# A two-layer recurrent model: the softplus maximum and what follows it moved by one unit, expert loads ahead of C rows, the turn of sequences B first

## The chip, the cores and the metric

One core of a Trainium2 chip, with its engines TensorE (PE), VectorE (DVE), ScalarE (ACT), GpSimd (POOL) and the queue of SyncE (SP). The metric is the device time of one execution in microseconds (us), as the median of several.

## What is computed

Input: 8 sequences of 1024 tokens, 128 channels, float32. Two layers follow one another, each `x = x + s * silu(f)` on `xn = layernorm(x)`. In both `s` is a selective state space:

```
x, z  = xn @ W_in            (256 channels each)
xl    = silu(causal_conv4(x))
dt    = softplus(...xl...)   (layer 1: clipped to 1e-4 .. 10)
h_t   = exp(dt_t * A) * h_{t-1} + dt_t * B_t * xl_t      (16 states per channel)
y_t   = sum over the states of h_t * C_t
s     = (y (+ xl * D in layer 0), gated by silu(z)) @ W_out   (layer 1: layernorm before W_out)
```

`f` is in layer 0 a mixture of 16 small experts, the top 4 weighted; in layer 1 one of 8 experts for each token, with a hidden size of 512.

## The kernel before, in words

Channels lie on the 128 partitions in two halves (c = 0, 1), and time along the row. For one sequence and layer there are 2 halves x 16 states = 32 **units**; a **body** is the 32 units of one sequence in one layer. Sixteen bodies follow each other, 0 to 7 with layer 0's scans, 8 to 15 with layer 1's; body -1 is the front of the first sequence, body 16 the back of the last.

A unit k does this:
- ACT: `decay = exp(dt * A)` (L910), three units ahead.
- PE: B's row spread over the partitions into PSUM (L876, "B product"), one unit ahead, into one of two buffers.
- DVE: the inject, `b_ps = u * b_ps` (L927), and the scan (L935) that writes `hs`.
- POOL: `weighted = hs * c_sb` (L942), with the C row that SP loads three units ahead (`sp_core`).
- PE: 8 transposes that add weighted into `y_ps` (L894, "y"), two units behind.

Each engine runs its instructions in the order in which the program has them, so what is put between two units holds up the next unit if it waits. In body n the engines also do the **front** of sequence n+1, the normalization of n+2, the **back** of n-1, and the experts. The unit in which each step stands comes from tables: `FRONT` and `BACK` (a step's name, its unit and its side buffer in PSUM), the `S_...` numbers (gates, silu, softplus, u) and the `E_...` numbers (the normalization). `FRONT[0]` and `BACK[0]` serve bodies whose next sequence is in layer 0, the second ones all others. The units in `AFTER_B` are those in which PE does the front's and back's products after the B product and not ahead of it.

The steps that the change touches:
- **Softplus** of half c, begun at unit `S_SP[layer][c]`: ACT makes |v|, Exp, and two Ln; POOL adds (L980, one unit on); ACT takes an Exp of that (L658, two on); DVE takes the maximum (L821, two on; DVE does a unit's side work between the inject and the scan of the next, so it stands in the loop three on); POOL adds it into dt (L983, three on); in layer 1 DVE clips (L824, four on). Then POOL makes `u = dt * xl` (L974) at `S_U`. Half 1's u (L952) is made in unit 1 of the next body.
- **Normalization**: ACT sums and squares (L570, L575), POOL makes `nmr` (L596), ACT writes `xn` in two halves (L589), PE transposes each (`tr0`, `tr1`, L482). `x_tok`, `xn` and `sum_tok` also serve as softplus buffers.
- **bf16 split** of B (`pool_split`): POOL forms two remainders (L961, L966).
- **Layer-1 experts**: 15 blocks of 128 tokens, two units each. SP loads block i+1 (`block_x`, L354) and its expert's weights (L356) in even units, once ACT has taken block i's product (`YT`), and stores a block's output (L363). Block 0 is loaded in the last unit of the body before. In each unit the C row's issue comes first, and it waits for POOL's weighted of the unit before.

## Time and profile before

| | us |
|---|---|
| median of 3 runs | 2434.03 (2429.28 to 2434.21) |
| the profiled execution | 2437.77 |
| its span | 2436.0 |
| busy DVE | 2062.5 (85%) |
| busy PE / weight loads | 1972.3 (81%) / 1424.6 (58%) |
| busy POOL | 1667.3 (68%) |
| busy ACT | 1529.8 (63%) |
| start of body 0 | 98.8 |
| bodies 0 to 6 | 98.8 to 1061.4 |
| body 7 | 1061.4 to 1198.7 |
| bodies 8 to 14 | 1198.7 to 2269.4 |

The span runs from the first to the last instruction; the execution is 1.8 us longer. A busy share is an average over stages with different limits, so the waits of a stage are read in that stage. "A <- B" in a row of waits is idle time of A that B's end ended.

### The profile page before, as it was taken

How to read it: one execution, taken by the hardware profiler on the slowest of the kernel's cores; microseconds unless marked ns; L12 is line 12 of the kernel's file. 1: busy time of each engine (PE TensorE's matmuls, PEld its weight loads, DVE VectorE, ACT ScalarE, POOL GpSimd, SP SyncE). 2: the span in 40 equal slices, each digit the busy share in tenths (PEclk: the TensorE clock that was granted, in tenths of full speed). 3: DMA queues.
4: the chain of work that ended last, by engine and by line, in shares of the span. 5: the costliest groups of instructions: out<-in, count | busy, mean ns of one | idle time of the engine just before them, and what ended most of it. 6: DMA issues, size and time to landing. Idle time of an engine off the chain costs nothing.

```text
span 2436.0 us, 34256 instructions
## 1 busy us (share of the span) xinstructions
PE 1972.3 (81%) x10936; PEld 1424.6 (58%) x10936; DVE 2062.5 (85%) x1900; ACT 1529.8 (63%) x3026; POOL 1667.3 (68%) x804
## 2 busy tenths in 40 slices
PE   6687888878787888868698897888979879798785
PEld 3355655555564655545465675656766667566564
DVE  3398989989898989989898888888888888888894
ACT  4657574656656564656658576585766857667553
POOL 0457676766757676777867777776777766777764
PEclk8887998889898998889699898997979989799796
DMA  1344443444443443434566666666666666566662
GB/s 43 103 130 129 141 132 131 147 132 139 125 144 122 146 132 127 151 130 139 162 204 203 192 216 186 199 205 195 200 194 207 200 192 201 187 201 203 204 218 94
DMA packets 189113, 396.18 MB, mean 163 GB/s; under 512 B 20800, under 2 KB 105088, under 8 KB 188928
## 3 DMA queue, kind: packets, MB, share of 16 engines
q1 hardware_dynamic: 182880, 384.63, 49.9%
q0 software_dynamic: 4096, 8.40, 1.1%
q8 instruction: 94, 1.54, 0.3%
q10 hardware_dynamic: 1952, 0.87, 0.1%
q14 instruction: 91, 0.75, 0.1%
HBM read 370.36 MB, written 23.46 MB: 162 GB/s over the span
## 4 chain that ended last, share of the span: by engine, by line
PE 34%; issue 24%; DVE 16%; POOL 15%; ACT 7%; DMA 3%; SPq 0%; POOLq 0%; ACTq 0%; DVEq 0%
POOL weighted L942 8%; PE y_ps L894 7%; DVE hs L935 6%; DVE b_ps L927 6%; PE side_ps L494 5%; PE b_ps L876 4%; PE side_ps L391 3%; DMA block_x<-sorted_x 3%; PE side_ps L381 2%; PE side_ps L539 2%; PE side_ps L526 2%; POOL sp_t L980 1%; POOL sorted_x L434 1%; PE side_ps L547 1%; ACT decay L910 1%
## 5 line engine op out<-in xcount | busy, mean ns | idle before, releaser
L942 POOL TENSOR_TENSOR weighted<-hs,c_sb 128x1024 f32<-128x1024 f32 x512 | 1210.6, 2368 | 628.9 <-DVE hs L935 529.9
L935 DVE TENSOR_TENSOR_SCAN hs<-decay,b_ps 128x1024 f32<-128x1024 f32 x512 | 1168.8, 2283 | 22.3
L927 DVE TENSOR_TENSOR b_ps<-u,b_ps 128x1024 f32<-128x1024 f32 x512 | 620.4, 1212 | 154.3 <-PE b_ps L876 146.4
L894 PE MATMUL y_ps<-ident,weighted 128*128 128x128 f32 x4096 | 613.7, 299 | 8.6 <-POOL weighted L942 7.4
L910 ACT ACTIVATE decay<-dt,A 128x1024 f32<-128x1024 f32 x512 | 585.6, 1144 | 39.4 <-DVE hs L935 38.8
L894 PEld LDWEIGHTS y_ps<-ident,weighted 128*128 128x128 f32 x4096 | 546.0, 157 | 103.4 <-issue 36.4
L876 PE MATMUL b_ps<-parts,spread 96*128 96x512 bf16 x1024 | 342.3, 419 | 184.0 <-DVE hs L935 181.5
L876 PEld LDWEIGHTS b_ps<-parts,spread 96*128 96x128 bf16 x1024 | 88.8, 104 | 323.3 <-DVE hs L935 223.0
L494 PE MATMUL side_ps<-xnT,conv_mm 128*128 128x512 f32 x512 | 241.2, 615 | 0.8 <-ACT xl L606 0.8
L606 ACT ACTIVATE xl<-side_ps,conv_b 128x512 f32<-128x512 f32 x64 | 44.0, 688 | 187.0 <-PE side_ps L494 187.0
L494 PEld LDWEIGHTS side_ps<-xnT,conv_mm 128*128 128x128 f32 x512 | 97.4, 198 | 105.2 <-issue 99.6
L391 PE MATMUL side_ps<-block_xT,expert 128*128 128x128 f32 x960 | 144.5, 300 | 13.1 <-ACT block_y L405 13.1
L391 PEld LDWEIGHTS side_ps<-block_xT,expert 128*128 128x128 f32 x960 | 134.3, 216 | 17.2 <-ACT block_y L405 10.7
L377 PE MATMUL side_ps<-ident,block_x 128*128 128x128 f32 x120 | 37.6, 313 | 93.3 <-DMA block_x<-sorted_x 66.3
L589 ACT ACTIVATE xn<-x_tok,nmr,rstd 128x128 f32<-128x128 f32 x128 | 52.4, 480 | 93.0 <-POOL nmr L596 93.0
L403 ACT ACTIVATE block_xT<-side_ps 128x128 f32<-128x128 f32 x120 | 32.9, 274 | 121.6 <-PE side_ps L383 96.8
L410 ACT ACTIVATE values<-side_ps,expert 128x128 f32<-128x128 f32 x224 | 63.5, 364 | 61.3 <-PE side_ps L391 61.3
L381 PE MATMUL side_ps<-expert,keys 128*128 128x128 f32 x512 | 81.1, 310 | 24.7 <-ACT keys L410 24.6
L410 ACT ACTIVATE keys<-side_ps,expert 128x128 f32<-128x128 f32 x256 | 72.7, 366 | 33.2 <-PE side_ps L391 32.5
L381 PEld LDWEIGHTS side_ps<-expert,keys 128*128 128x128 f32 x512 | 75.4, 226 | 26.6 <-ACT keys L410 26.3
L547 PE MATMUL side_ps<-keys,xnT 128*128 128x512 f32 x128 | 84.9, 751 | 4.9 <-ACT dt L631 2.6
L377 PEld LDWEIGHTS side_ps<-ident,block_x 128*128 128x128 f32 x120 | 17.9, 150 | 107.2 <-issue 60.2
(171 smaller groups left out, 2870.9 us busy)
## 6 DMA issues: line engine op xcount, KB each, us to landing
c_sb<-c_rows SPq DMA_DIRECT2D x512, 512.0 KB, 3.8
expert<-in_experts SPq DMA_DIRECT2D x120, 578.0 KB, 4.8
block_x<-sorted_x SPq DMA_DIRECT2D x120, 64.0 KB, 3.5
sorted_y<-block_y SPq DMA_DIRECT2D x120, 64.0 KB, 3.6
x_tok<-in_x SPq DMA_DIRECT2D x8, 512.0 KB, 4.5
x_back<-in_x SPq DMA_DIRECT2D x8, 512.0 KB, 5.9
x<-x_back SPq DMA_DIRECT2D x8, 512.0 KB, 3.3
x_tok<-x SPq DMA_DIRECT2D x8, 512.0 KB, 5.7
```

The source lines that it names most:

```text
L377: mm = pe.transpose(bank[:, DM:DM + P], block_x[i % 2][:, :], ident[:, :])
L381: pe.matmul(bank[:, 0:DM], hidden[n % 2][:, m * P:(m + 1) * P], expert[n % 2][:, FF + m * DM:FF + (m + 1) * DM], start=(m == 0), stop=False)
L391: mm = pe.matmul(bank[:, m * P:(m + 1) * P], expert[i % 2][:, m * P:(m + 1) * P], block_xT[i % 2][:, :], start=True, stop=True)
L410: a = act.activation(hidden[i % 2][:, m * P:(m + 1) * P], bank[:, m * P:(m + 1) * P], ACT.Relu, bias=expert[i % 2][:, 2 * FF + m:2 * FF + ...
L494: mm = pe.matmul(bank[:, :], conv_mm[layer][:, c, tap, :], xnT[:, col:col + HALF], start=(tap == 0), stop=(tap == TAPS - 1))
L547: pe.matmul(bank[:, :], xnT[:, TAPS + j * P:TAPS + (j + 1) * P], keys[:, :], start=True, stop=True).then_inc(done, 1)
L876: mm = pe.matmul(b_ps[kb % 2][:, cols], spread[:, n, :], parts[side][:, cols], start=True, stop=True)
L894: mm = pe.matmul(y_ps[:, cols], weighted[third(kr)][:, cols], ident[:, :], is_transpose=True, start=(layer == 1 and n == 0 and j % 4 == 0) ...
L910: act.activation(decay[ka % 4][:, :], dt[p if own else 1 - p][:, c, :], ACT.Exp, scale=A[layer][:, c, n:n + 1]).then_inc(decay_ready, 1)
L927: dve.tensor_tensor(b_ps[k % 2][:, :], u[:, c, :], b_ps[k % 2][:, :], ALU.mult).then_inc(inject_ready, 1)
L935: dve.tensor_tensor_scan(hs[third(k)][:, :], decay[k % 4][:, :], b_ps[k % 2][:, :], 0.0, ALU.mult, ALU.add)\
L942: pool.tensor_tensor(weighted[third(k)][:, :], hs[third(k)][:, :], c_sb[k % 4][:, :], ALU.mult)\
```

## The change

Four things, none of which adds or drops an arithmetic operation:
1. DVE's softplus maximum, POOL's addition into dt and DVE's clip stand one unit later; u of half 0 two units later (26 to 28). The normalization's steps stand one unit later, so that xn's first half is written in unit 31 and its second in unit 0 of the next body, by a new call there. ACT has a wait more, for the maximum that read the buffer which xn is written to.
2. In bodies with a layer-0 front, most steps of the first half of the front and the back stand one unit later (transposes, convolutions, logits, gates, silu, y transposes, output). In both kinds of body the units 0 and 1 are now "B first" on PE; in those with a layer-0 front unit 3 too.
3. SP handles expert blocks ahead of the C row of the same unit, and block 0's load stands in unit 30 in place of 31.
4. POOL does a unit's bf16 remainder ahead of its softplus addition, where both stand in one unit (25 in layer 1).

```diff
--- before.py
+++ after.py
@@ -220,20 +220,20 @@
 
 
         FRONT = [
-            [(0, "tr0", 0), (0, "tr1", 1), (1, "x00", 0), (2, "x01", 1), (5, "logits", 0), (7, "x10", 0), (9, "x11", 0),
-             (10, "z0", 1), (10, "z1", 0), (11, "z2", 1), (11, "z3", 0), (15, "proj0", 0), (17, "proj1", 0),
+            [(0, "tr0", 0), (1, "tr1", 1), (2, "x00", 0), (3, "x01", 1), (6, "logits", 0), (8, "x10", 0), (10, "x11", 0),
+             (10, "z0", 1), (11, "z1", 0), (11, "z2", 1), (12, "z3", 0), (15, "proj0", 0), (17, "proj1", 0),
              (19, "dt00", 0), (21, "dt01", 0), (23, "dt10", 0), (25, "dt11", 0)],
             [(0, "tr0", 1), (1, "tr1", 1), (2, "logits", 1), (4, "x00", 1), (6, "x01", 1), (7, "ranks", 1), (9, "x10", 1),
              (11, "x11", 1), (12, "z0", 1), (14, "z1", 1), (16, "dt00", 1), (17, "z2", 1), (18, "z3", 1), (19, "dt01", 1),
              (20, "proj0", 1), (22, "proj1", 1), (23, "dt10", 1), (25, "dt11", 1)],
         ]
         BACK = [
-            [(3, "yT0", 0), (3, "yT1", 1), (4, "yT2", 0), (4, "yT3", 1), (6, "out0", 1), (8, "out1", 1)],
+            [(4, "yT0", 0), (4, "yT1", 1), (5, "yT2", 0), (5, "yT3", 1), (7, "out0", 1), (9, "out1", 1)],
             [(3, "yT0", 1), (5, "yT2", 1), (8, "yT1", 1), (10, "yT3", 1), (13, "out0", 1), (15, "out1", 1)],
         ]
         AT = [{n: k for k, n, _ in FRONT[f] + BACK[f]} for f in range(2)]
 
-        AFTER_B = [{0, 1, 2, 13, 15, 17, 19, 21, 23, 25}, {3, 8, 14, 15, 16, 22}]
+        AFTER_B = [{0, 1, 2, 3, 13, 15, 17, 19, 21, 23, 25}, {0, 1, 3, 8, 14, 15, 16, 22}]
         BLOCKS_AFTER_B = {14, 15, 20, 21}
         FIRST_LOGITS, FFN_AT = 11, (12, 2)
 
@@ -441,10 +441,10 @@
 
 
 
-        E_LOAD, E_MEAN, E_RSTD, E_SHIFT, E_NORM = 25, 27, 28, 29, (30, 31)
-        S_GATE, S_SILU_X = (6, 2), (12, 12)
-        S_SILU_Z, S_MUL, S_ADD = (12, 19), 21, (9, 22)
-        S_REST, S_SP, S_U = (19, 23), ((22, 26), (21, 26)), (26, 26)
+        E_LOAD, E_MEAN, E_RSTD, E_SHIFT, E_NORM = 25, 28, 29, 30, (31, UNITS)
+        S_GATE, S_SILU_X = (7, 2), (13, 12)
+        S_SILU_Z, S_MUL, S_ADD = (13, 19), 21, (10, 22)
+        S_REST, S_SP, S_U = (19, 23), ((22, 26), (21, 26)), (28, 28)
         MID, LOW = (0, 2 * NS), (2 * NS, 4 * NS)
 
         def sp_front(sp, B, layer, s, g, q, k):
@@ -452,8 +452,6 @@
                 r = RANK if layer == 0 else 0
                 sp.wait_ge(rows_ready, 2 * g + 2)
                 sp.dma_start(c_dram[q], proj_rows[r + NS:r + 2 * NS, :]).then_inc(c_stored, 16)
-            if layer == 1 and k == UNITS - 1:
-                sp_load_block(sp, B, s, q, 0)
 
         def at(layer, k, names):
 
@@ -583,6 +581,7 @@
                 n = E_NORM.index(k)
                 if n == 0:
                     act.wait_ge(nmr_ready, g + 1)
+                    at_least(act, log_ready, CH * g)
                     if layer == 1:
                         at_least(act, scattered, 16 * TILES * s)
                 for j in range(4 * n, 4 * n + 4):
@@ -815,11 +814,11 @@
                 dve.tensor_scalar(block_expert[q][:, :], expert_f[:, :], float(E1 - 1), None, ALU.min)\
                     .then_inc(experts_ready, 1)
             for c in range(CH):
-                if k == S_SP[layer][c] + 2:
+                if k == S_SP[layer][c] + 3:
                     dve.wait_ge(high_ln, CH * g + c + 1)
                     dve.wait_ge(low_ready, CH * g + c + 1)
                     dve.scalar_tensor_tensor(sp_e[c], sp_e[c], -LN_ERROR, sp_a[c], ALU.add, ALU.max).then_inc(log_ready, 1)
-                if layer == 1 and k == S_SP[layer][c] + 4:
+                if layer == 1 and k == S_SP[layer][c] + 5:
                     dve.wait_ge(dt_ready, CH * g + c + 1)
                     dve.tensor_scalar(dt[q][:, c, :], dt[q][:, c, :], 1e-4, 10.0, ALU.max, ALU.min).then_inc(clipped, 1)
         rest_ready = sem("rest_ready")
@@ -978,7 +977,7 @@
                 if k == S_SP[layer][c] + 1:
                     pool.wait_ge(low_ln, CH * g + c + 1)
                     pool.tensor_tensor(sp_t, sp_t, sp_a[c], ALU.add).then_inc(shifted, 1)
-                if k == S_SP[layer][c] + 3:
+                if k == S_SP[layer][c] + 4:
                     pool.wait_ge(log_ready, CH * g + c + 1)
                     pool.tensor_tensor(dt[q][:, c, :], dt[q][:, c, :], sp_e[c], ALU.add).then_inc(dt_ready, 1)
 
@@ -1122,6 +1121,10 @@
 
             def body(g, like):
                 for k in range(UNITS):
+                    if layer_at(like) == 1:
+                        sp_blocks(sp, (g, like), g - SEQS, like % 2, k)
+                    if layer_at(like + 1) == 1 and k == UNITS - 2:
+                        sp_load_block(sp, (g, like), g + 1 - SEQS, (like + 1) % 2, 0)
                     sp_core(sp, g, k, like % 2, like)
                     if like >= 1:
                         layer, s = local(g - 1, like - 1)
@@ -1134,8 +1137,6 @@
                     if like + 2 < 2 * SEQS and k == E_LOAD:
                         layer, s = local(g + 2, like + 2)
                         sp_load_x(sp, layer, s, g + 2)
-                    if layer_at(like) == 1:
-                        sp_blocks(sp, (g, like), g - SEQS, like % 2, k)
 
             over_bodies(sp, body)
             sp.wait_ge(stored, 16 * (2 * SEQS + 2))
@@ -1248,6 +1249,9 @@
                     if like + 2 < 2 * SEQS:
                         layer, s = local(g + 2, like + 2)
                         act_norm(act, layer, s, g + 2, k)
+                    if like >= 0 and like + 1 < 2 * SEQS and k == 0:
+                        layer, s = local(g + 1, like + 1)
+                        act_norm(act, layer, s, g + 1, UNITS)
                     act_core(act, g, k, like % 2, like)
                     if like + 1 < 2 * SEQS:
                         act_low(act, layer_at(like + 1), g + 1, k)
@@ -1369,8 +1373,8 @@
                         pool_u(pool, g, like % 2, layer_at(like))
                     if like + 1 < 2 * SEQS:
                         layer, s = local(g + 1, like + 1)
+                        pool_split(pool, (g, like), layer, g + 1, (like + 1) % 2, k)
                         pool_front(pool, layer, g + 1, (like + 1) % 2, k)
-                        pool_split(pool, (g, like), layer, g + 1, (like + 1) % 2, k)
                     if like + 2 < 2 * SEQS:
                         pool_norm(pool, g + 2, k)
                     if layer_at(like - 1) is not None:
```

**DVE, end of the last body with a front** (layer-1 scans and front; "hs<-decay,b_ps" is the scan). Before, from the inject of unit 29's loop on:

```order
L927 TENSOR_TENSOR b_ps<-u,b_ps 128x1024
L821 SCALAR_TENSOR_TENSOR sum_tok<-sum_tok,xn 128x1024
L935 SCALAR_TENSOR_TENSOR hs<-decay,b_ps 128x1024
L927 TENSOR_TENSOR b_ps<-u,b_ps 128x1024
L935 SCALAR_TENSOR_TENSOR hs<-decay,b_ps 128x1024
L927 TENSOR_TENSOR b_ps<-u,b_ps 128x1024
L824 TENSOR_SCALAR dt<-dt 128x1024
L935 SCALAR_TENSOR_TENSOR hs<-decay,b_ps 128x1024
L927 TENSOR_TENSOR b_ps<-u,b_ps 128x1024
L935 SCALAR_TENSOR_TENSOR hs<-decay,b_ps 128x1024
L927 TENSOR_TENSOR b_ps<-u,b_ps 128x1024
```

And of the change, from one inject later on:

```order
L926 TENSOR_TENSOR b_ps<-u,b_ps 128x1024
L820 SCALAR_TENSOR_TENSOR sum_tok<-sum_tok,xn 128x1024
L934 SCALAR_TENSOR_TENSOR hs<-decay,b_ps 128x1024
L926 TENSOR_TENSOR b_ps<-u,b_ps 128x1024
L934 SCALAR_TENSOR_TENSOR hs<-decay,b_ps 128x1024
L823 TENSOR_SCALAR dt<-dt 128x1024
L926 TENSOR_TENSOR b_ps<-u,b_ps 128x1024
L934 SCALAR_TENSOR_TENSOR hs<-decay,b_ps 128x1024
L926 TENSOR_TENSOR b_ps<-u,b_ps 128x1024
L934 SCALAR_TENSOR_TENSOR hs<-decay,b_ps 128x1024
L926 TENSOR_TENSOR b_ps<-u,b_ps 128x1024
```

The maximum of half 1 stands one inject and scan later, and the clip stands behind the body's last scan, ahead of the next body's first inject, where there was one inject and scan between.

**SP, the turn into the last body.** Before:

```order
L363 DMA sorted_y<-block_y 128x128
L863 DMA c_sb<-c_rows 128x1024 x2
L363 DMA sorted_y<-block_y 128x128
L863 DMA c_sb<-c_rows 128x1024
L354 DMA block_x<-sorted_x 128x128
L355 TENSOR_LOAD block_expert
L355 ISA x2
L356 ISA
L356 DMA expert<-in_experts 128x1156
L863 DMA c_sb<-c_rows 128x1024
L354 DMA block_x<-sorted_x 128x128
```

The change:

```order
L363 DMA sorted_y<-block_y 128x128
L354 DMA block_x<-sorted_x 128x128
L355 TENSOR_LOAD block_expert
L355 ISA x2
L356 ISA
L356 DMA expert<-in_experts 128x1156
L862 DMA c_sb<-c_rows 128x1024 x2
L354 DMA block_x<-sorted_x 128x128
L355 TENSOR_LOAD block_expert
L355 ISA x2
L356 ISA
L356 DMA expert<-in_experts 128x1156
L862 DMA c_sb<-c_rows 128x1024 x2
```

Block 0's load followed the second C row behind the last block's store; it now follows that store at once. Block 1's load stands ahead of the C row of its unit.

**PE, the same turn** (b_ps is the B product, "ident,xn" tr0 and tr1, y_ps y). Before:

```order
L377 MATMUL side_ps<-ident,block_x 128x128
L482 MATMUL side_ps<-ident,xn 128x128 x4
L876 MATMUL b_ps<-parts,spread 128x512 x2
L894 MATMUL y_ps<-ident,weighted 128x128 x8
L391 MATMUL side_ps<-block_xT,expert 128x128 x4
L482 MATMUL side_ps<-ident,xn 128x128 x4
L876 MATMUL b_ps<-parts,spread 128x512 x2
L894 MATMUL y_ps<-ident,weighted 128x128 x8
```

The change:

```order
L377 MATMUL side_ps<-ident,block_x 128x128
L875 MATMUL b_ps<-parts,spread 128x512 x2
L480 MATMUL side_ps<-ident,xn 128x128 x4
L893 MATMUL y_ps<-ident,weighted 128x128 x8
L391 MATMUL side_ps<-block_xT,expert 128x128 x4
L875 MATMUL b_ps<-parts,spread 128x512 x2
L480 MATMUL side_ps<-ident,xn 128x128 x4
L893 MATMUL y_ps<-ident,weighted 128x128 x8
```

Both B products changed places with the transposes of xn that stood ahead of them; block 0's transpose is still ahead of the first.

**POOL, units 23 to 26 of the last body with a front.** Before:

```order
L942 TENSOR_TENSOR weighted<-hs,c_sb 128x1024
L961 TENSOR_TENSOR u<-proj_rows,parts 32x1024
L942 TENSOR_TENSOR weighted<-hs,c_sb 128x1024
L983 TENSOR_TENSOR dt<-dt,sp_e 128x1024
L942 TENSOR_TENSOR weighted<-hs,c_sb 128x1024
L966 TENSOR_TENSOR parts<-u,mid 32x1024
L942 TENSOR_TENSOR weighted<-hs,c_sb 128x1024
L974 TENSOR_TENSOR u<-dt,xl 128x1024
```

The change:

```order
L960 TENSOR_TENSOR u<-proj_rows,parts 32x1024
L941 TENSOR_TENSOR weighted<-hs,c_sb 128x1024 x2
L965 TENSOR_TENSOR parts<-u,mid 32x1024
L982 TENSOR_TENSOR dt<-dt,sp_e 128x1024
L941 TENSOR_TENSOR weighted<-hs,c_sb 128x1024 x2
L979 TENSOR_TENSOR sp_t<-sp_t,xn 128x1024
L941 TENSOR_TENSOR weighted<-hs,c_sb 128x1024
L973 TENSOR_TENSOR u<-dt,xl 128x1024
```

The addition of half 0 into dt left its unit for the next, where it stands behind the remainder, and u is two units later.

## Rows read from the trace of the kernel before

**Rows 1.** The windows of bodies 0 to 6 and 8 to 14. Columns: stretch, length, busy us.

```profile
98.80:1061.40 962.60, 781.98 (x4135) 540.45 (x4136) 876.24 (x789) 574.10 (x939) 667.97 (x294) 0.88 0.42 133
...
1198.70:2269.40 1070.70, 908.38 (x5355) 686.21 (x5355) 913.71 (x834) 740.93 (x1630) 779.56 (x398) 0.89 0.63 199
```

**Rows 2.** DVE's waits in bodies 0 to 6: total us, times, longest.

```profile
DVE sum_tok L821 <- ACT xn L658: 36.7, 8, 9.9
...
DVE b_ps L927 <- PE b_ps L876: 27.0, 22, 2.9
...
DVE sp_e L821 <- ACT x_tok L658: 9.7, 7, 1.4
```

**Rows 3.** DVE's waits in bodies 8 to 14.

```profile
DVE b_ps L927 <- PE b_ps L876: 103.9, 71, 7.6
...
DVE sum_tok L821 <- ACT xn L658: 20.6, 7, 4.0
...
DVE sp_e L821 <- ACT x_tok L658: 11.3, 7, 1.7
```

**Rows 4.** PE's waits in bodies 8 to 14.

```profile
PE side_ps L377 <- DMA block_x<-sorted_x: 56.6, 17, 6.2
```

**Rows 5.** DVE's timeline, body 9's end and the turn: start, length, idle before.

```profile
1462.31 1.23 DVE L821 SCALAR_TENSOR_TENSOR sp_e<-sp_e,x_tok 128x1024 f32<-128x1024 f32 x1 [1.59 <-ACT x_tok L658]
...
1465.65 1.21 DVE L927 TENSOR_TENSOR b_ps<-u,b_ps 128x1024 f32<-128x1024 f32 x1
...
1466.89 2.29 DVE L935 TENSOR_TENSOR_SCAN hs<-decay,b_ps 128x1024 f32<-128x1024 f32 x1
...
1470.66 2.84 DVE L824 TENSOR_SCALAR dt<-dt 128x1024 f32<-128x1024 f32 x1 [0.35 <-POOL dt L983]
...
1486.91 1.57 DVE L821 SCALAR_TENSOR_TENSOR sum_tok<-sum_tok,xn 128x1024 f32<-128x1024 f32 x1 [3.13 <-ACT xn L658]
...
1495.45 0.69 DVE L824 TENSOR_SCALAR dt<-dt 128x1024 f32<-128x1024 f32 x1
...
1505.49 1.23 DVE L927 TENSOR_TENSOR b_ps<-u,b_ps 128x1024 f32<-128x1024 f32 x1 [3.63 <-PE b_ps L876]
```

**Rows 6.** SP's queue at that turn: start, length.

```profile
1493.58 0.36 SPq L363 DMA_DIRECT2D sorted_y<-block_y  x1
...
1498.39 0.32 SPq L863 DMA_DIRECT2D c_sb<-c_rows  x1
...
1498.82 0.36 SPq L354 DMA_DIRECT2D block_x<-sorted_x  x1
```

**Rows 7.** PE's timeline at that turn.

```profile
1503.21 0.47 PE L377 MATMUL side_ps<-ident,block_x 128*128 128x128 f32 x1 [6.22 <-DMA block_x<-sorted_x]
...
1505.17 1.91 PE L894 MATMUL y_ps<-ident,weighted 128*128 128x128 f32 x8
...
1509.65 1.04 PE L894 MATMUL y_ps<-ident,weighted 128*128 128x128 f32 x8
```

**Rows 8.** POOL's timeline in the same stretch.

```profile
1473.02 2.46 POOL L966 TENSOR_TENSOR parts<-u,mid 32x1024 bf16<-32x1024 f32 x1
...
1490.76 2.36 POOL L942 TENSOR_TENSOR weighted<-hs,c_sb 128x1024 f32<-128x1024 f32 x1 [3.36 <-DVE hs L935]
...
1507.17 2.36 POOL L942 TENSOR_TENSOR weighted<-hs,c_sb 128x1024 f32<-128x1024 f32 x1 [6.39 <-PE y_ps L894]
```

**Rows 9.** The view of line 821, durations in ns min/median/max.

```profile
L821 DVE SCALAR_TENSOR_TENSOR sp_e<-sp_e,x_tok x16: 1224/2196/3189, 80.0 to 2229.5; 128x1024 f32<-128x1024 f32 x16
...
L821 DVE SCALAR_TENSOR_TENSOR sum_tok<-sum_tok,xn x16: 1224/1226/2186, 97.7 to 2255.3; 128x1024 f32<-128x1024 f32 x16
```

**Rows 10.** The page's DMA issues, last column median us to landing.

```profile
c_sb<-c_rows SPq DMA_DIRECT2D x512, 512.0 KB, 3.8
...
block_x<-sorted_x SPq DMA_DIRECT2D x120, 64.0 KB, 3.5
```

**Rows 11.** DVE's waits in body 15 and after it.

```profile
DVE b_ps L927 <- PE b_ps L876: 12.7, 7, 5.6
```

## The prediction

> **What bounds the kernel now.** I read the windows first. A body is one sequence's 32 scan units. The seven bodies with a layer-0 scan and a layer-0 front (0 to 6) take 962.6 us, 137.5 each; the seven with a layer-1 scan and a front (8 to 14) take 1070.7 us, 153.0 each [rows 1]. In both, DVE has the most to do: 876.2 us and 913.7 us. In layer 1 PE is level with it (908.4 us busy, 129.8 a body), so there DVE and PE take turns at being late.
>
> Then the waits, by stretch. DVE in bodies 0 to 6: 36.7 us for the softplus of half 1 (L821, ACT's xn), 9.7 us for that of half 0, 27.0 us for B products [rows 2]. The longest of the 36.7, 9.9 us, is the wait that ends in the front ahead of body 0; the other seven make 26.8, so 3.8 a body, and half 0 has 1.4. In bodies 8 to 14: 103.9 us for B products, 20.6 and 11.3 us for the two halves, thus 14.8, 2.9 and 1.6 a body [rows 3]. PE in that stretch waits 56.6 us for block_x from memory, up to 6.2 at once, 8.1 a body [rows 4].
>
> The timelines show how. At the end of a layer-1 body DVE stands 1.59 us and then 3.13 us ahead of L821, with the next scan behind it in order [rows 5]. At the turn SP is behind a C row: it issues that at 1498.39, and only then block 0's load (1498.82). PE takes the block at 1503.21 after 6.22 us of nothing, with xn's transposes and B product 1 behind it; DVE gets B at 1505.49, 3.63 us late [rows 5, 6, 7]. After such a pause eight y transposes take 1.91 us instead of 1.04 [rows 7].
>
> **The change, part by part.** Sizes: an inject takes 1.21 us and a scan 2.29 us [rows 5], so one unit of delay gives a waited-for result about 3.5 us.
>
> Softplus, layer 0 (7 bodies). The producers (Exp, two Ln, POOL's sum, ACT's second Exp) stay; DVE's maximum goes a unit later. Half 0's 1.4 is covered whole; of half 1's 3.8 some 0.3 is left. But a stall of DVE also lets POOL run dry: POOL sits idle 3.36 us meanwhile [rows 8]. L821 takes 1.22 us at the least, half 1 mostly so (median 1.23), half 0 at the median 2.20 [rows 9]. Without the stall half 1 should look like half 0: +1.0 us. What is late next is the turn: dt's addition and nmr follow on POOL one unit later, so ACT's first half of xn comes 3 to 4 us into the new body, where B product 1 no longer stands behind it, but the y transposes and B product 2 do. I take 0.1 us for it, between -1 (tr1 is out of the way) and +4 (B product 2 late by a unit and more). Net 5.2 - 0.3 - 1.0 - 0.1 = 3.8 a body, 27 us. The one-unit shifts of conv, logits, gates and yT move work against the same neighbours; I count 0, bounds +-1 a body, since the B waits there are small (27.0 in seven bodies).
>
> Beside this stands a rule of the Trainium skill (SBUF — State Buffer, "Who interferes with whom" and "SBUF: two separate sides"): a VectorE operation with two SBUF inputs and a GpSimd operation that reads SBUF exclude one another for the whole instruction. Of the rows, 1.22 to 3.19 us for L821 agree [rows 9]. It speaks against the change: with POOL always busy, the worst meeting costs a whole POOL operation, and 1.0 us in the sum would be up to 2.4, the result some 20 us higher.
>
> Softplus, layer 1 (7 bodies and the one that crosses over). 4.5 us of waits go, but the clip after it (L824) waits for POOL's dt. Now it waits 0.35 us at half 0 [rows 5]. POOL's order puts the bf16 remainder (2.46 us [rows 8]) ahead of that dt, in the same unit. dt then ends 2.4 (weighted) + 2.4 + 2.4 (dt, of weighted's size) = 7.2 us after scan 25; the clip comes up 3.5 + 1.2 = 4.7 us after it: 2.5 us of wait, 2.2 more than now. Half 1's clip comes after scan 31 with no inject between: weighted and dt end 4.7 us after scan 30, scan 31 ends 3.5 after: +1.2. And +1.0 for L821 as above. Net 4.5 - 2.2 - 1.2 - 1.0 = 0.1 a body: nothing. Bounds: the whole 4.5 if these meet hidden, -2 if the clip of half 1 takes 2.84 instead of 0.69 [rows 5].
>
> The turn and the blocks, layer 1 (7 turns). Block 0's load goes from after the last C row to just behind the store of the last block, one unit up: in rows 6 that store was issued at 1493.58, the load at 1498.82, 5.2 us. Landing takes 3.5 us at the median [rows 10], so block_x is there about when PE comes (0 to 1 us of wait). In the other even units a load now waits only for ACT to take the block product, not for POOL's weighted of the unit before; most of the rest of the 8.1 goes. Weighted 0 sat idle 6.39 us for y products that PE was late with [rows 8]; that goes too. PE's freed time counts nearly in full in the first seven units, because x00 and x01 keep PE late there (DVE waits 14.8 a body): 6.5 of 8.1, 45 us. Lower bound 3.3 a turn (only the wait like the 3.63), upper 10 (the slow clock's doubles as well).
>
> Body 15 has the same block loads without a front: 12.7 us of DVE waits for B [rows 11], of which I take 8. The C rows move behind the block's wait on SP; their cover is the lead of three units (10 us) against 3.8 us of landing [rows 10]; if that were gone each late row would delay POOL, which has slack of its own. Cost 0. In the front before body 0 nothing hides POOL's order: u (2.4, a POOL operation of weighted's size) stands behind the second sum: -2.
>
> Sum: 27 + 0 + 45 + 8 - 2 = 78 us. The profiled execution took 2437.8 us (span 2436.0); 2437.8 - 78 = 2360. It lies 3.7 above the median of the runs, 2434.0, so 2356.
>
> **The rivals.** (a) PE takes DVE's place. For: PE and DVE are level in layer 1, and its 129.8 us of work a body stay whole [rows 1]. Then a turn gives its lower bound 3.3 (23 us), layer 0 half (14), body 15 four, less 2: 39, so 2395. Against: that the pause stands at PE itself.
> (b) The tail of layer 1 pays too: POOL has room, the clips hide and L821 stays short: 8 times 4.0 more (32) and 7 from layer 0: 2317. Against: the sum of the three POOL operations above.
> (c) Slower. The turn is where ACT's xn holds PE in order: B product 2 behind tr0, tr1 behind ACT's second half, now made after ACT's tr0 copy. Each layer-0 turn has only some 1 us of room. If xn comes 5 us or more later than I reckon, from POOL working off dt, nmr and two weighted in a row, all 15 turns pay: the gain is eaten at 78 / 15 = 5.2 a turn; at 8 a turn (the longest wait of DVE for B is 7.6 [rows 3]) it is 2434 + 120 - 78 = 2476. For: ACT has no copy of nmr but POOL's, which comes last in POOL's unit. Against: in layer 1 nmr is made before the body ends, and in layer 0 the x00 convolution, which stood ahead of y 31, is now behind it.
> (d) The waits only change their names, 2434.
>
> **How the numbers follow.** Forecast 2335 to 2380: 0.48. (a) 2380 to 2428: 0.2. (b) 2300 to 2335: 0.19. (c) 0.08. (d) 0.05. Range 2308 to 2408: it leaves out (c), (d) and the edges. What a measurement here can tell is about 0.2%, 5 us. Faster 0.87, same 0.05, slower 0.08.
>
> **What would show it.** Right: DVE's waits at the maximum below 5 us in bodies 0 to 6 and below 5 in 8 to 14 (46.4 and 31.9 now [rows 2, 3]); PE's for block_x in layer 1 below 15; weighted 0 soon after scan 0; the clip's waits from 0.35 a body to 2 and more; half 1's maximum near 2.2 us; layer-0 bodies near 133.7, layer-1 near 146.5. Wrong: layer-1 bodies at 150 with PE's waits for the blocks gone (a); the clip's wait absent (b); B waits at units 2 to 5 of a body longer than those taken away, behind L482 (c).

## The result

The changed kernel takes 2348.98 us (median of 4, 2344.01 to 2350.46) and the kernel before 2434.12 (4 runs): ratio 0.9647, 95% interval 0.9622 to 0.9671. 2356 was forecast, with 2308 to 2408 as the range. The profiled execution took 2348.05 (span 2346.2), 89.7 us less than that of before (2437.77). Where they went, with the sum of the prediction beside it, by the inject that starts each body:

| | before | after | gained | predicted |
|---|---|---|---|---|
| start of body 0 | 98.8 | 94.2 | 4.6 | -2 |
| bodies 0 to 6 | 962.6 | 937.7 | 24.9 | 27 |
| body 7 | 137.3 | 138.1 | -0.8 | 0 |
| bodies 8 to 14 | 1070.7 | 1020.7 | 50.0 | 45 |
| body 15 to the end | 166.6 | 155.4 | 11.1 | 8 |

By the medians the gain is 85 us, by these two executions 89.7, against 78 in the sum; so the parts of the table can be off by a few us in all.

The page of after, its span and its line of busy times:

```profile
span 2346.2 us, 34270 instructions
...
PE 1932.3 (82%) x10936; PEld 1403.0 (60%) x10936; DVE 2092.3 (89%) x1900; ACT 1527.0 (65%) x3026; POOL 1681.7 (72%) x804
```

The windows of after for bodies 0 to 6, 7 and 8 to 14 (columns as in [rows 1]):

```profile
94.20:1031.90 937.70, 759.76 (x4134) 532.12 (x4134) 893.79 (x788) 571.90 (x935) 670.40 (x291) 0.90 0.42 136
1031.90:1170.00 138.10, 102.22 (x515) 67.42 (x515) 128.07 (x114) 79.06 (x120) 107.59 (x53) 0.82 0.44 147
1170.00:2190.80 1020.80, 900.03 (x5371) 681.73 (x5371) 925.26 (x835) 742.87 (x1639) 789.51 (x398) 0.91 0.64 208
```

Beside [rows 1] DVE is idle 43.9 us in bodies 0 to 6 (86.4 before) and 95.5 in bodies 8 to 14 (157.0 before), but busy 17.6 and 11.6 us longer, with the same instructions. So not all of an idle time that goes is a gain. Waits in bodies 8 to 14 of after, DVE's and then PE's for blocks (total us, times, longest):

```profile
DVE b_ps L926 <- PE b_ps L875: 53.3, 53, 2.3
...
DVE dt L823 <- POOL dt L982: 22.0, 15, 2.5
...
PE side_ps L377 <- DMA block_x<-sorted_x: 1.7, 2, 1.6
```

The waits at the maximum [rows 3] are gone, those for B fell from 103.9 to 53.3, and PE's for blocks from 56.6 [rows 4] to 1.7. New are 22.0 us of the clip for POOL; one of these 15 waits (1.3 us) belongs to the end of body 7, so bodies 8 to 14 have 20.7, where they had 2.3 before. The end of body 9 and the turn, on DVE, then SP, then PE (start, length, idle before), against [rows 5 to 7]:

```profile
1436.16 2.82 DVE L823 TENSOR_SCALAR dt<-dt 128x1024 f32<-128x1024 f32 x1 [2.27 <-POOL dt L982]
...
1449.17 2.47 DVE L820 SCALAR_TENSOR_TENSOR sum_tok<-sum_tok,xn 128x1024 f32<-128x1024 f32 x1
...
1458.60 0.69 DVE L823 TENSOR_SCALAR dt<-dt 128x1024 f32<-128x1024 f32 x1 [1.32 <-POOL dt L982]
1459.21 1.22 DVE L926 TENSOR_TENSOR b_ps<-u,b_ps 128x1024 f32<-128x1024 f32 x1
...
1462.74 1.21 DVE L926 TENSOR_TENSOR b_ps<-u,b_ps 128x1024 f32<-128x1024 f32 x1
...
1453.00 0.32 SPq L363 DMA_DIRECT2D sorted_y<-block_y  x1
1453.44 0.36 SPq L354 DMA_DIRECT2D block_x<-sorted_x  x1
...
1456.43 0.42 PE L377 MATMUL side_ps<-ident,block_x 128*128 128x128 f32 x1
1457.34 1.03 PE L875 MATMUL b_ps<-parts,spread 96*128 96x512 bf16 x2 [0.49 <-DVE hs L934]
1460.54 1.11 PE L480 MATMUL side_ps<-ident,xn 128*128 128x128 f32 x4 [2.16 <-ACT xn L588]
```

SP issues block 0's load 0.44 us after the store, where 5.2 us lay between them. PE takes the block without a wait and makes B product 1 before it waits 2.16 us for xn, and DVE's first two injects of the body come without a stall of their own. Weighted 0 of that body waits 1.93 us for y products, where it had waited 6.39 [rows 8]. The clip waits 2.27 and 1.32 us, where 2.5 and 1.2 had been worked out.

### The profile page after: what moved, and what is told of

It reads as the page before. It is cut to its first block, busy times and chain, and to the rows that moved or that the text cites. A ratio compares the mean times of both kernels' runs of the same rounds, so it can differ in the third digit from the quotient of the medians.

```text
span 2346.2 us, 34270 instructions
## 1 busy us (share of the span) xinstructions
PE 1932.3 (82%) x10936; PEld 1403.0 (60%) x10936; DVE 2092.3 (89%) x1900; ACT 1527.0 (65%) x3026; POOL 1681.7 (72%) x804
## 4 chain that ended last, share of the span: by engine, by line
PE 33%; issue 21%; POOL 21%; DVE 13%; ACT 9%; DMA 1%; ACTq 0%; POOLq 0%; SPq 0%; DVEq 0%
POOL weighted L941 13%; PE y_ps L893 8%; PE side_ps L492 6%; DVE b_ps L926 5%; DVE hs L934 4%; PE b_ps L875 3%; PE side_ps L391 2%; PE side_ps L499 2%; PE side_ps L381 2%; POOL dt L982 2%; POOL g_tok L439 1%; PE side_ps L524 1%; POOL u L973 1%; PE side_ps L537 1%; PE side_ps L560 1%
## 5 line engine op out<-in xcount | busy, mean ns | idle before, releaser
L941 POOL TENSOR_TENSOR weighted<-hs,c_sb 128x1024 f32<-128x1024 f32 x512 | 1229.8, 2405 | 532.4 <-DVE hs L934 464.4
L893 PEld LDWEIGHTS y_ps<-ident,weighted 128*128 128x128 f32 x4096 | 539.5, 156 | 106.9 <-issue 30.1
L560 PEld LDWEIGHTS side_ps<-values,expert 128*128 128x128 f32 x512 | 72.7, 207 | 33.0 <-ACT expert L689 23.4
L560 PE MATMUL side_ps<-values,expert 128*128 128x128 f32 x512 | 74.5, 292 | 18.0 <-ACT expert L689 18.0
L545 PE MATMUL side_ps<-keys,xnT 128*128 128x512 f32 x128 | 72.5, 649 | 17.6 <-ACT dt L630 10.2
L381 PE MATMUL side_ps<-expert,keys 128*128 128x128 f32 x512 | 75.4, 295 | 8.5 <-ACT keys L410 8.5
L381 PEld LDWEIGHTS side_ps<-expert,keys 128*128 128x128 f32 x512 | 70.2, 212 | 10.2 <-ACT keys L410 9.9
```

The costliest lines, as they stand in the source:

```text
L381: pe.matmul(bank[:, 0:DM], hidden[n % 2][:, m * P:(m + 1) * P], expert[n % 2][:, FF + m * DM:FF + (m + 1) * DM], start=(m == 0), stop=False)
L545: pe.matmul(bank[:, :], xnT[:, TAPS + j * P:TAPS + (j + 1) * P], keys[:, :], start=True, stop=True).then_inc(done, 1)
L560: mm = pe.matmul(bank[:, 0:DM], scoredT[j % 2][:, m * P:(m + 1) * P], values[:, m, :], start=(m == 0), stop=(m == 3))
L893: mm = pe.matmul(y_ps[:, cols], weighted[third(kr)][:, cols], ident[:, :], is_transpose=True, start=(layer == 1 and n == 0 and j % 4 == 0) ...
L941: pool.tensor_tensor(weighted[third(k)][:, :], hs[third(k)][:, :], c_sb[k % 4][:, :], ALU.mult)\
```

## Experiments

All ratios are to the kernel before on the same chip. Line numbers are those of each kernel.

**The blocks alone: e1.** Before, with SP's two edits.

```diff
-            if layer == 1 and k == UNITS - 1:
-                sp_load_block(sp, B, s, q, 0)
...
+                    if layer_at(like) == 1:
+                        sp_blocks(sp, (g, like), g - SEQS, like % 2, k)
+                    if layer_at(like + 1) == 1 and k == UNITS - 2:
+                        sp_load_block(sp, (g, like), g + 1 - SEQS, (like + 1) % 2, 0)
                     sp_core(sp, g, k, like % 2, like)
```

> The kernel before with SP's edits alone: blocks ahead of the C row, block 0 in unit 30. My theory (the block's load stood in PE's way, and PE's freed time counts nearly in full in layer 1): 45 us from the seven turns and what follows them, 8 to 11 us from body 15, so 2378 to 2385 us; PE's waits for block_x in bodies 8 to 14 below 10 us (56.6 before). Rival (a), PE takes DVE's place: only the wait at the turn, 3.3 us seven times, and 4 in body 15: 2405 to 2410 us. Rival, the C rows pay for it: POOL waits for c_sb, 2420 us or more.

Measured: 2377.16 us, ratio 0.9776 [0.9752, 0.9801]. Its window of bodies 8 to 14, and then PE's wait for blocks there:

```profile
1198.00:2218.20 1020.20, 890.12 (x5351) 666.74 (x5351) 920.41 (x835) 737.93 (x1631) 781.41 (x398) 0.92 0.65 209
```

```profile
PE side_ps L377 <- DMA block_x<-sorted_x: 2.3, 2, 1.3
```

These bodies are as long as those of the whole change (1020.7): SP's order by itself gives the 50 us there, and 11.8 us in body 15, where the whole change has 11.1. Bodies 0 to 7 are as before. DVE's waits for B in bodies 8 to 14 fall from 103.9 to 45.4 us; those at unit 1 (3.1 us a body before) and unit 7 (3.5) go nearly whole. Of PE's 56.6 us for blocks before, 40.6 stood at the turn, ahead of block 0, and 16 at later blocks. The two edits on SP weren't run apart. The two profiled executions are 63 us apart, the medians 55, so some us of the parts are the difference of one execution from the next.

**The softplus and the normalization alone: e3.** Before, with the maximum, dt, clip, u and normalization moved, POOL's order, and `tr1` of layer 0 in unit 1.

```diff
-        E_LOAD, E_MEAN, E_RSTD, E_SHIFT, E_NORM = 25, 27, 28, 29, (30, 31)
+        E_LOAD, E_MEAN, E_RSTD, E_SHIFT, E_NORM = 25, 28, 29, 30, (31, UNITS)
...
-                if k == S_SP[layer][c] + 2:
+                if k == S_SP[layer][c] + 3:
```

> The kernel before with the softplus, dt, clip, u and normalization shifted as in the change, POOL's order changed too, and tr1 of layer 0 in unit 1 (its x00 stays there); SP, the other table entries and the B-first units stay as before. My theory: layer 0's tails give 25 us, layer 1's nothing, the front ahead of body 0 some 5: 2434 - 30 = 2404 us, if the later xn costs nothing. Rival: the later xn holds PE up at the turn, because the transposes of layer 1 still stand ahead of B and x00 of layer 0 directly behind tr1: 2 to 3 us a turn, 15 turns, 2434 - 30 + 35 = 2439 us. The truth would tell how much of the change the table shifts carry.

Measured: 2389.29 us, 0.9827 [0.9803, 0.9852]: 43 us, more than the theory's. Bodies 0 to 6 gave 20.4, the front ahead of body 0 gave 4.1, body 15 7.7; body 7 lost 5.6. Bodies 8 to 14 gave 17.1, although the pause for blocks stayed. DVE's waits there:

```profile
DVE b_ps L928 <- PE b_ps L877: 100.7, 71, 7.5
DVE dt L825 <- POOL dt L984: 22.1, 15, 2.5
```

The two parts together (55 + 43) are 13 more than the change (85). In bodies 8 to 14 the overlap is complete: with the blocks first, the softplus shift is worth nothing more there (1020.2 against 1020.7). So it is in body 15: 11.8 and 7.7 us apart, 11.1 together.

**The remainder later: e2.** After, with POOL's second remainder of layer 1 in unit 26, out of the way of half 0's dt.

```diff
-            if k == S_REST[layer] + 2:
+            low = S_REST[layer] + 2 + layer
+            if k == low:
```

> The changed kernel, with the second bf16 remainder of layer 1 in unit 26 instead of 25, so that POOL's addition into dt of half 0 has its unit for itself. My theory: the clip's wait in unit 27's loop (2.5 us in body 7, 1.6 in the mean of 8 to 14, which sums to 14) goes, and nothing takes its place: 2349 - 14 = 2335 us, 2333 to 2340. Rival: B's product for unit 27 (0.7 us of wait in the mean) or POOL, now with three double units in a row, takes the place: 2345 to 2350.

Measured: 2333.90 us, 0.9600 [0.9574, 0.9627], as expected. Bodies 8 to 14 take 1007.3. The clip's waits there halved (this and the 22.0 of after both count the one at the end of body 7):

```profile
DVE dt L823 <- POOL dt L983: 10.7, 9, 1.3
```

**dt ahead of weighted: e10.** e2, with both additions into dt ahead of the weighted product of their unit.

```diff
-                if k == S_SP[layer][c] + 3:
+        def pool_dt(pool, layer, g, q, k):
+            for c in range(CH):
+                if k == S_SP[layer][c] + 4:
...
+                    if like + 1 < 2 * SEQS:
+                        pool_dt(pool, layer_at(like + 1), g + 1, (like + 1) % 2, k)
                     if 0 <= like < 2 * SEQS:
                         pool_core(pool, g, k)
```

> The second experiment's kernel, with POOL's two additions into dt ahead of the weighted product of their unit instead of behind it. DVE's maximum ends about 2 us before the scan of its unit, and POOL is idle then for lack of that scan, so the addition should lie in a hole and weighted start 0.3 us late. My theory: the clip's wait behind scan 31 (1.32 us, eight bodies) goes, nmr and xn come 2.3 us earlier, PE's 2 us of waiting for xn and DVE's 0.6 us at the y product of unit 2 go: 2334 - 10.6 - about 8 = 2315 us, 2310 to 2326. Rival: PE's work bounds the layer-1 bodies in their first 24 units, so only the clip's 10 us count: 2323. Rival: the addition now holds the shared SBUF port or weighted, and DVE pays it back: 2334 or more.

Measured: 2316.07 us (2310.81 to 2320.42), 0.9523 [0.948, 0.9565], the fastest of all, with bodies 8 to 14 in 999.0 (8.3 less than e2) and bodies 0 to 6 in 932.1 (4.9 less, as much as half 1's maxima got shorter there: 22.3 to 17.3 us). Of the clip's waits one is left in the whole execution, and the view of line 820 (ns, min/median/max) has lost the long case of half 1:

```profile
DVE dt L823 <- POOL dt L986: 1.2, 1, 1.2
```

```profile
L820 DVE SCALAR_TENSOR_TENSOR sum_tok<-sum_tok,xn x16: 1225/2475/2545, 88.8 to 2150.5; 128x1024 f32<-128x1024 f32 x16
```

**xn first again in layer 1: e4.** After, without the units 0 and 1 in `AFTER_B[1]`.

```diff
-        AFTER_B = [{0, 1, 2, 3, 13, 15, 17, 19, 21, 23, 25}, {0, 1, 3, 8, 14, 15, 16, 22}]
+        AFTER_B = [{0, 1, 2, 3, 13, 15, 17, 19, 21, 23, 25}, {3, 8, 14, 15, 16, 22}]
```

> The changed kernel with units 0 and 1 of the bodies without a layer-0 front taken out of the B-first set, so that the transposes of xn stand ahead of the B product again. My theory (the block's load is what freed the turn): PE waits 2.2 us for xn's first half a turn, of which B product 1 has 2.8 us of room: 0 to 1 us a turn, 2349 to 2357 us. Rival (B first is what carries the turn): 3 us and more a turn, 2373 us or more.

Measured: 2355.54 us, 0.9684 [0.9659, 0.9710]. Body 7 is 4.3 us longer, 8 to 14 are the same (1020.5).

**Layer 0's tables as before: e6.** After, with convolutions, logits, gates, silu and y transposes of layer-0 fronts in their old units.

```diff
-            [(0, "tr0", 0), (1, "tr1", 1), (2, "x00", 0), (3, "x01", 1), (6, "logits", 0), (8, "x10", 0), (10, "x11", 0),
+            [(0, "tr0", 0), (1, "tr1", 1), (1, "x00", 0), (2, "x01", 1), (5, "logits", 0), (7, "x10", 0), (9, "x11", 0),
```

> The changed kernel without the one-unit shift of layer 0's first half of front and back (conv, logits, gates, silu, z, yT, out, and unit 3 in the B-first set); tr1 of layer 0 stays in unit 1. The first experiment and the third gained 55 and 43 us apart, 98 in sum, the whole change 85. My theory: the two overlap in layer 1 (both make the turn's pause shorter), so the shift is not what costs: layer 0's bodies take 4.5 us more in the seven without it, so 2354 us, 2350 to 2360. Rival: the shift gives the 13 us back, then 2336 us.

Measured: 2349.65 us, 0.9653 [0.961, 0.9696]: the shift is worth nothing that can be told. DVE's waits in bodies 0 to 6, of e6 and then of after:

```profile
DVE zs L988 <- PE y_ps L893: 23.6, 6, 4.7
DVE b_ps L926 <- PE b_ps L875: 14.9, 14, 2.9
```

```profile
DVE b_ps L926 <- PE b_ps L875: 22.0, 25, 2.2
...
DVE zs L988 <- PE y_ps L893: 3.1, 4, 1.0
```

It takes 20 us from the wait at the take-over of y, and gives 7 to the waits for B, 6 to those for decay (3.5 and 9.5 us) and 4 to DVE's busy time; bodies 0 to 6 differ by 2.5 us only.

**More B first: e7, e5.** e7 is e2 with unit 4 in `AFTER_B[0]`; e5 is e7 with the units 11, 17 and 23 in `AFTER_B[1]`.

```diff
-        AFTER_B = [{0, 1, 2, 3, 13, 15, 17, 19, 21, 23, 25}, {0, 1, 3, 8, 14, 15, 16, 22}]
+        AFTER_B = [{0, 1, 2, 3, 4, 13, 15, 17, 19, 21, 23, 25}, {0, 1, 3, 8, 11, 14, 15, 16, 17, 22, 23}]
```

> The changed kernel with the remainder in unit 26 (as in the second experiment) and unit 4 of the layer-0 table put in the B-first set, so that yT0 and yT1 stand behind B product 5. DVE waits 1.9 us for that product in each of bodies 0 to 6. If PE's order is what makes it late: 13 us below the second experiment's 2334, so 2321, with the wait gone. If PE as a whole is late there, the wait moves to unit 6: 2334.

> As the one before, and in the other table units 11, 17, 22 and 23 B first too (22 was): x11, z2 and dt10 behind their B products. DVE waits 1.25, 1.23 and 2.31 us for the products that stand behind them, in bodies 8 to 14, and 2.5 in body 7. Where PE is late by its order alone all of this goes: 8 times 4.5 = 36 us, 2285. Where PE's work as such is late (129 us of work in bodies of 144 us) half comes back a unit later: 2303. Nothing: 2321.

Measured: e7 2336.50, 0.9593 [0.9551, 0.9636]; e5 2335.05, 0.9580 [0.954, 0.9621]; e2 has 0.9600. Neither gains what can be told, and e5's expectations all fell. In e7 the wait for B at unit 5 of bodies 0 to 6 fell from 1.8 us a body to 1.05, and those at units 11, 16, 17 and 23 grew by 1.4 in all. In e5 the waits for B in bodies 8 to 14 went from 59.2 us in e2 and 55.1 in e7 to 46.1 (one of 2.31 at unit 24 to 0.60, one of 1.5 at unit 12 to nothing), yet the bodies take 1003.9 and with e7's table 1004.3: new ones stand at units 13 and 25, at the take-over of y, and at decay. What is left there isn't an order of single products that these units could mend.

**What lengthens the maximum of half 1: e8, e9.** After, with POOL's operations beside the maximum of layer 0 made short.

```diff
-                pool.tensor_tensor(u[:, 0, :], dt[q][:, 0, :], xl[q][:, 0, :], ALU.mult).then_inc(u_ready, 1)
+                n = 8 if layer == 0 and B[1] >= 0 else LEN
+                pool.tensor_tensor(u[:, 0, 0:n], dt[q][:, 0, 0:n], xl[q][:, 0, 0:n], ALU.mult).then_inc(u_ready, 1)
```

> The changed kernel with POOL's u of half 0 over 8 columns instead of 1024 in layer 0 from the second sequence on (the rest of u is left out, so the output is another). If the maximum of half 1 waits for whichever POOL operation is under way when it comes, weighted 29 takes u's place there and the maximum still takes about 3.2 us. If it is slowed by the load of POOL in sum, it should fall by some tenths to 1 us.

> As the one before, with the addition into dt of half 0 over 8 columns too (the rest left out). POOL is then in step with the scans and weighted 29 starts at the end of scan 29, 1.1 us before the maximum comes, so by the same theory the maximum takes 2.4 us as in layer 1, and 1.22 only where POOL stands idle. If POOL's operations do not matter: 3.2 in both.

POOL and DVE, first in after, then in e8, then in e9:

```profile
623.56 2.36 POOL L973 TENSOR_TENSOR u<-dt,xl 128x1024 f32<-128x1024 f32 x1
625.87 5.76 POOL L941 TENSOR_TENSOR weighted<-hs,c_sb 128x1024 f32<-128x1024 f32 x2
...
623.81 3.19 DVE L820 SCALAR_TENSOR_TENSOR sum_tok<-sum_tok,xn 128x1024 f32<-128x1024 f32 x1
```

```profile
757.04 2.34 POOL L941 TENSOR_TENSOR weighted<-hs,c_sb 128x1024 f32<-128x1024 f32 x1
757.13 3.33 DVE L820 SCALAR_TENSOR_TENSOR sum_tok<-sum_tok,xn 128x1024 f32<-128x1024 f32 x1
```

```profile
754.82 2.35 POOL L941 TENSOR_TENSOR weighted<-hs,c_sb 128x1024 f32<-128x1024 f32 x1
755.62 2.64 DVE L820 SCALAR_TENSOR_TENSOR sum_tok<-sum_tok,xn 128x1024 f32<-128x1024 f32 x1
```

The two executions (one each, 2351.34 and 2346.72 us, with another output) serve for these rows alone. The maximum ends 1.08 us after POOL's operation in after (627.00 against 625.92), 1.08 in e8, 1.09 in e9, though it lasts 3.19, 3.33 and 2.64 and though u was shrunk in two of the three. So it isn't u that lengthens it, but whatever POOL operation is under way when it starts.

**A held copy: e11, e12.** Looking for DVE's 11.6 us more in bodies 8 to 14, the groups of DVE by line show one copy of eight numbers a partition (the gate's `wanted<-top`, unit 2). Before:

```profile
L766 DVE COPY wanted<-top 128x8 f32<-128x8 f32 x7 | 1.2, 175 | 0.2
```

After (columns: busy us, mean ns, idle), and one case with POOL's instructions around it:

```profile
L765 DVE COPY wanted<-top 128x8 f32<-128x8 f32 x7 | 15.2, 2179 | 0.2
```

```profile
1473.05 2.92 DVE L765 COPY wanted<-top 128x8 f32<-128x8 f32 x1
...
1472.57 0.96 POOL L439 DMA_INDIRECT g_tok<-sorted_y,slot_of  x1 [0.30 <-issue]
1473.55 2.38 POOL L941 TENSOR_TENSOR weighted<-hs,c_sb 128x1024 f32<-128x1024 f32 x1
```

It begins 0.48 us into the time in which POOL writes an indirect transfer's descriptors, and ends with the weighted product behind that (1475.97 against 1475.93). The five held copies begin 0.35 to 0.50 us into such a write; in the kernel before the copies took 0.17 us: where a write is near they begin 0.05 to 0.07 ahead of it (0.09 behind its start in one case). e4, e2 and e10 have one held copy each in these bodies, e1 has about as much as after (15.1 us), e7 11.6 us of copies. e11 is after with ACT making this copy; e12 is the same edit on e4.

```diff
-                dve.tensor_copy(wanted[:, :, 8:9], top[:, :, 0:1]).then_inc(gate_step1, 1)
...
+                    if layer_at(like + 1) == 1 and k == S_GATE[1] + 1:
+                        act.wait_ge(gate_step1, 5 * (g + 1 - SEQS) + 2)
+                        act.activation(wanted[:, :, 8:9], top[:, :, 0:1], ACT.Copy).then_inc(gate_step1, 1)
```

> The changed kernel with one small step moved to another engine: the copy of 8 numbers a partition in unit 2 of a layer-1 front (wanted<-top), which DVE did between the inject of unit 3 and its scan, is done by ACT at the end of its unit 3. Nothing is left out. In the kernel before all eight copies took 0.17 us. In the change five of eight took 2.9 to 3.05 us: each began 0.35 to 0.5 us into POOL's second descriptor write of unit 2 and ended with the weighted product behind that; those in bodies 8 to 14 sum to 15.2 us where they were 1.2. THEORY (the change moved DVE onto POOL's work there and paid up to 14 us for it, which the body lengths hide): bodies 8 to 14 fall from 1020.8 by 9 to 14 us to 1007 to 1012, the median to 2335 to 2340. RIVAL (DVE comes late for the scan but PE is the one that is late next, so the hold is only a wait under another name): within 3 us of 2349, with DVE's waits for B products at 65 us and more in place of 53.3.

> The kernel with xn's transposes ahead of B products 1 and 2 again in layer-1 fronts (the run that took 2355.5, with bodies 8 to 14 as long as the change's), and the copy of wanted on ACT as in the run beside it. In the earlier run one copy of seven was held, 2.9 us; in the change five were, 14 us. THEORY (B first is worth something in layer 1, and the held copies hid it in that comparison): bodies 8 to 14 stay at 1017 to 1021, and this kernel is 8 to 16 us slower than the one beside it: 2350 to 2355. RIVAL (B first is worth nothing in bodies 8 to 14, as the earlier comparison read): bodies 8 to 14 within 3 us of those of the run beside it, the median 4 us above it, which is body 7's.

Measured: e11 2343.41 us (2339.68 to 2352.94), 0.9635 [0.9606, 0.9663]; e12 2364.92 (2350.49 to 2368.09), 0.9718 [0.9684, 0.9752]. e11's window and waits of bodies 8 to 14:

```profile
1173.00:2195.90 1022.90, 896.35 (x5371) 676.47 (x5371) 916.33 (x827) 741.99 (x1646) 788.57 (x398) 0.92 0.64 208
```

```profile
DVE b_ps L924 <- PE b_ps L873: 61.6, 55, 4.3
DVE idle L299 <- ACT wanted L1258: 2.8, 2, 1.4
```

DVE is 9 us less busy than in after, waits 8 more for B and 2.8 for the copy that ACT now makes; the bodies take 1022.9. e7 says the same: it has 8 us more of copies than e2 in these bodies, and they are 3 us shorter. So the held copy had cost nothing that these bodies kept: the theory fell for e11, though its profiled execution was 9.5 us above its median and the median leaves room for some 5 us. e12's bodies 8 to 14 take 1020.4, within 3 us of e11's, so B first is worth nothing there, in this pair too. The whole is 21.5 us slower nevertheless, and that neither theory had. The profiled executions are only 11.6 us apart, and 10.6 of these lie ahead of the part that differs: bodies 0 to 6 take 950.1 against 939.5, with the same instructions in the same order (body 7 is 3.0 longer). The rest of the 21.5 is in no profile. The next paragraph is about the 10.6.

**Two lengths of one body.** Body 6 of after, body 6 of e11 (the same instructions in layer 0) and body 6 of before, each with its window (granted clock: third number from the end):

```profile
898.85:1031.94 133.09, 108.59 (x600) 76.67 (x600) 127.49 (x115) 81.82 (x134) 96.78 (x43) 0.91 0.43 139
```

```profile
897.02:1033.54 136.52, 111.52 (x600) 78.34 (x600) 127.88 (x114) 81.78 (x134) 96.78 (x43) 0.89 0.42 136
...
942.50:955.96 13.46, 10.92 (x43) 8.00 (x44) 11.03 (x9) 6.17 (x8) 9.64 (x5) 0.75 0.44 144
```

```profile
924.87:1061.40 136.53, 112.11 (x601) 77.93 (x602) 125.35 (x114) 82.01 (x135) 95.74 (x43) 0.89 0.43 136
```

In e11 the units 10 to 12 have a mean granted clock of 0.75 (part of them at 1.2 GHz, the rest at 2.4), and take 13.46 us; in after they have 1.00 and take 10.86, and its one slow stretch between units 3 and 26 comes in units 14 and 15, which take 7.4 us; e11 has one there too (7.8 us) beside the one in 10 to 12. Of the executions with after's instructions in these bodies, after, e2 and e4 (and e8, with the short u) have 133.1 in bodies 5 and 6, e11 and e12 136.5 (e9 goes from 133.2 to 136.1). e5 and e7, with unit 4 B first, have 136.5 to 136.7; the kernel before and e1 have 136.5. That is up to 3.4 us a body from one execution to another, 10 in e11's bodies 4 to 6. It is why the rows can't tell whether e7's longer bodies 0 to 6 (943.1 against 937.0) are its edit's doing, and why no difference below some 12 us is read here from the length of bodies 0 to 6.

## Why the prediction was right, and where it was not

The median lies in the range because the largest term, the turn and the blocks, was right in mechanism and nearly in size. The total of 78 against 85 owes something to luck as well: the front and the layer-1 tails came out by other means than the sum has, and in layer 0 two errors nearly cancel.

- **Turn and blocks in layer 1: right in place and mechanism, 45 against 50.** e1 shows that SP's order does it by itself. The 6.5 of 8.1 us a turn was a little low: 7.2 were kept. "B first" at the turn, part of the same term, was tested by e4 and e12 and carries nothing in bodies 8 to 14; only body 7 is longer without it (4.3 us in e4, 3.0 in e12).
- **Layer-0 tails: 27 against 24.9, the sum near and its terms not.** "+1.0" for a longer maximum was mis-sized. The groups by line have half 1's seven maxima in bodies 0 to 6 at 24.7 us, 3.52 each, where [rows 9] have a median of 1.23: +2.3, and +0.3 for half 0. The prediction took half 0's median as the model; but half 1 starts 0.25 us into a POOL operation and sits through the rest of it. The view of line 820 in after, where the longest was in body 1:

```profile
L820 DVE SCALAR_TENSOR_TENSOR sum_tok<-sum_tok,xn x16: 1224/2479/5519, 89.5 to 2178.5; 128x1024 f32<-128x1024 f32 x16
```

  By the rule of the Trainium skill (SBUF — State Buffer, "Who interferes with whom") the worst meeting was to cost a whole POOL operation; the trace agrees for half 1 in layer 0 with 3.19 us, 2.0 more than alone, and goes past it with 5.52, where the maximum of body 1 ended 1.08 us after the second POOL operation. Longer maxima cost 18.2 us in these bodies, where the sum had 7.0. Two things made up for most of that: the waits at the maximum went whole (36.5 us, not 34.3), and DVE's other idle time fell by 6, of which the sum had nothing (B 27.0 to 22.0, y 7.8 to 3.1, but decay 3.2 to 9.5). That it stays so near 27 also needs the shorter of the two lengths of a body: e12, with the same instructions there, gains 12.5.
- **The front ahead of body 0: -2 predicted, +4.6 measured. Two steps were missed.** In the front DVE's maximum of half 0 stood ahead of the operation on an expert's score (L711), and while it waited for ACT that score held a side buffer of PE. Before:

```profile
79.97 1.22 DVE L821 SCALAR_TENSOR_TENSOR sp_e<-sp_e,x_tok 128x1024 f32<-128x1024 f32 x1 [6.31 <-ACT x_tok L658]
81.11 0.68 DVE L711 SCALAR_TENSOR_TENSOR expert<-side_ps,share 128x512 f32<-128x512 f32 x1
...
95.55 0.40 ACT L575 ACTIVATE scrap<-x_tok,minus_mean 128x128 bf16<-128x128 f32 x1
...
96.52 1.04 ACT L658 ACTIVATE xn<-sp_t 128x1024 f32<-128x1024 f32 x1
```

```profile
PE side_ps L534 <- DVE expert L711: 3.2, 1, 3.2
```

After:

```profile
75.65 0.69 DVE L710 SCALAR_TENSOR_TENSOR expert<-side_ps,share 128x512 f32<-128x512 f32 x1 [4.10 <-PE side_ps L545]
77.86 1.23 DVE L820 SCALAR_TENSOR_TENSOR sp_e<-sp_e,x_tok 128x1024 f32<-128x1024 f32 x1 [1.52 <-ACT x_tok L657]
...
89.53 1.22 DVE L820 SCALAR_TENSOR_TENSOR sum_tok<-sum_tok,xn 128x1024 f32<-128x1024 f32 x1 [8.71 <-ACT xn L657]
...
88.39 1.04 ACT L657 ACTIVATE xn<-sp_t 128x1024 f32<-128x1024 f32 x1
...
89.33 0.39 ACT L573 ACTIVATE scrap<-x_tok,minus_mean 128x128 bf16<-128x128 f32 x1
```

  The maximum of half 1 comes 8.1 us sooner, in three parts. The score before this one is already 2.1 us sooner (70.86 against 72.97); why, no run separates. This one is done 5.5 us sooner, and PE's products for dt of half 1 with it, as PE's wait of 3.2 us is gone. The last 2.7 come on ACT: the exponential of half 1 stood behind the eight squares of the next normalization (the last begins at 95.55), and with the normalization one unit later it stands ahead of them. Of the 8.1, 4.6 are left at the first inject, which stands 3.45 us for decay: POOL's additions and u, at which the prediction had looked, take back less than these gave. In bodies 0 to 6 the buffers gave little: the same wait of PE fell from 37.5 us (14 times) to 8.6, but others of its kind grew (behind L1024 from 1.1 to 18.4, of the products at L553 from 5.9 to 14.7), and PE's waits for side buffers that DVE had yet to empty sum to 47.7 before and 43.0 after.
- **Layer-1 tails: 0 predicted, and 0 found beside the blocks (e1 against after). The right number by luck.** Alone, in e3, bodies 8 to 14 gained 17.1 us, 2.4 a body, where the sum had 0.1: the clip's waits cost 18.4 us, 2.6 a body in place of 3.4, and the maxima didn't grow by 1.0 (half 1's seven grew by 4.0 us in after, half 0's shrank by 5.4). With the blocks first nothing of that is left. From e1 to after, 33.7 us of waits at the maximum go, and 18.4 of the clip's, 7.9 for B, one of 4.6 at the start of body 11 for which the profile shows no releaser, and 4.7 of longer work on DVE come. A sum of independent terms couldn't have that. e2 shows what the clip's wait at half 0 held back: 15 us. e10's 18 more aren't the clip's alone, since about 5 lie in layer 0.
- **Body 15: 8 against 11**; e1 by itself gives 11.8. **The one-unit shifts of layer 0's steps: 0**, as e6 confirms.
- **The rivals.** (a) PE takes DVE's place and a turn gives 3.3: refuted by e1. (b) The tail of layer 1 pays too: not in this kernel, the clip's waits are there; e10, which moves dt on POOL as well, comes to about its 2317, by other terms. (c) xn late at the turn: PE does wait 2.16 us for xn, but behind B product 1, and the first injects see none of it; nor are bodies 8 to 14 longer with xn ahead of it (e4, e12).
- **Left out of the prediction:** that a layer-0 body can stay as long as before though its waits are gone. In e11's bodies 4 to 6 all waits at the maximum are gone and each body is as long as before, with the same mean granted clock (0.89). Whether the clock's place makes the length or the length the place, no run separates.

## What to carry to other kernels

When a wait is moved off an engine, look at what the engine's next operations free for others, and then at whether that gain stays: in the front a buffer held behind a stalled instruction was worth 3.2 us, while in bodies 0 to 6 PE's waits for such buffers mostly changed their place. Before a VectorE operation with two SBUF inputs (or a small copy) gets a new place, see which GpSimd operation will be under way there and price the rest of that operation, not an average. And where two edits lengthen or shorten the same stretch, time each alone and both together; their gains here were 55 and 43 apart, 85 together.
